# Loading and normalising the first token tiles in pieces, and feeding later tiles one by one, in a fused attention and feed-forward kernel

## Chip, cores and metric

The kernel runs on all 8 cores of one Trainium2 chip. The metric is the device time in microseconds of the slowest core for one launch. No data is exchanged between cores: each of the four batches is shared by two cores, one with the even and one with the odd token rows. The "own" rows of a core are the 1024 whose output it computes, the "other" rows are the 1024 that it needs for keys and values alone.

## The reference

```python
xn = _layernorm(x, axis=-1)                       # no scale, no shift; x is [4, 2048, 2048] float32
q = (xn @ Wq).reshape(B, T, 16, 128); k = xn @ Wk; v = xn @ Wv      # one head of keys and values
scores = einsum('bihd,bjd->bhij', q, k) / sqrt(128), causal
out = einsum('bhij,bjd->bihd', softmax(scores), v).reshape(B, T, 2048) @ Wo + bo
ffn = einsum('bsh,dh->bsd', silu(xn @ w_gate.T) * (xn @ w_up.T), w_down)    # hidden size 8192
return x + out + ffn
```

## The kernel before, in words

Each engine has a program written out by hand, and semaphores connect them. The phases are these.

**Layer norm and transposition.** A tile is 128 token rows by 2048 channels in float32, 1 MB. Own tile t (0 to 7) is loaded by one DMA of SP (line 329) into its place in `y_sb`, which later accumulates the output. On VectorE `moments(t)` waits until the whole tile has landed, issues four `bn_stats` of 512 columns each (line 714), `bn_aggr` (717) and the addition of epsilon (719). GpSimd's `rstd(t)` (379) makes the inverse root. VectorE's `shift(t)` (723) makes the bias. ScalarE's `normalise(t)` (605) writes the whole normalised tile as bf16 in one instruction. TensorE's `transposes(t)` (434) waits for all of it, then turns eight 128x128 blocks into one PSUM buffer and eight into a second. VectorE's `xnt_out(t)` (727) and ScalarE's `xnt_out(t)` (610) copy one half each into `xnT`, from which all projections read.

**Slots.** The feed-forward part and the query projections are cut into slots. A slot is 16 matmuls of 128x128 by 128x512 into one of four PSUM buffers (`ring`), that is one weight chunk (128 columns of a weight matrix, all 2048 channels) for one half of the own tokens (four tiles). Slots 0 to 7 take chunks 0 to 7 (gate and up by turns) with tiles 0 to 3, and slots 8 to 15 the same eight chunks with tiles 4 to 7. `group(j)` (504) does a whole slot, `part(j, lo, hi)` (489) does the columns of tiles lo to hi-1 of it and waits until both engines have copied out tile hi-1. `bank_free` (419) makes a slot wait until the slot four places before has left its buffer: a gate slot leaves through ScalarE's tanh (636) and VectorE's product (739), an up slot through VectorE's product (743), all named `after_group`.

**Order at the start, before.** TensorE: transposes 0, 1, 2; slot 0 for tiles 0 and 1; transposes 3; slot 0 for tiles 2 and 3; slots 1 to 5; transposes 4; slot 6; transposes 5; slot 7; slots 8 and 9 for tiles 4 and 5; transposes 6 and 7; slots 8 and 9 for tiles 6 and 7; slots 10 to 15, with the own keys and values (465, 472) behind slots 13 and 15; then the first down projection (554). Everything behind that is one long row of slots, down projections, output projections and attention bursts, and is not edited.

**Queues.** GpSimd starts the loads of the weight chunks (366), which convert float32 to bf16 on the way, between its `rstd` instructions: chunks 0 and 1 when tile 1 has landed, chunk 2 after `rstd(1)`, chunk 3 after `rstd(2)`, chunks 4 to 7 after `rstd(3)`. The keys' and values' weights `wkv` (398) follow `rstd(5)`, and the four loads of the first down weights (374) follow `rstd(7)`. SP starts own tiles 0 to 3 at once, tiles 4 and 5 when chunk 3 has landed, 6 and 7 when chunk 5 has, the first two other tiles (334) when `wkv` has.

## Time and profile before

| what | us |
|---|---|
| median of 3 runs | 1764.97 (1764.06 to 2065.5) |
| the profiled execution's own time | 1763.81 |
| its span, core by core | 1759.1 to 1762.1, the longest on core 2 |
| TensorE busy on core 2 | 1724 of the 1762 |
| mean granted TensorE clock | 0.998 to 0.999 of full speed on each core |

The span is from the first to the last instruction of a core, and the execution's own time is 1.7 us longer than the longest span. All rows are those of core 2, from the span's start, unless another core is named. "PE" is TensorE's matmuls, "PEld" its weight loads, "DVE" VectorE, "ACT" ScalarE, "POOL" GpSimd, and a "q" behind an engine is its sequencer, which starts DMAs. "Idle before" is the time in which an engine did nothing ahead of an instruction, with what ended it behind the arrow.

### The profile page before, as it was taken

Reading aid. Unit: us, or ns where it says so; the run is one execution under the profiler, and the core shown is the slowest. Engines: PE = TensorE matmul, PEld = TensorE weight load, DVE = VectorE, ACT = ScalarE, POOL = GpSimd, SP = SyncE. Lnnn points to the kernel's source line nnn. Section 1 sums busy time; section 2 is a strip of 40 time slices with the busy share of each in tenths; the row PEclk is TensorE's granted clock in tenths of the full one; section 3 lists DMA queues with packets and bytes.
Section 4 is the critical chain, followed back from the end, with each engine's and each line's share of the span. In section 5 each row is a group of like instructions: output and inputs, shape, how many; then the busy total and the mean of one; then the engine's idle time right before and its main releaser. Section 6 shows DMA issues by size and latency. Waiting matters only on the chain.

```text
span 1761.9 us, 25812 instructions; the slowest of 8 cores (1759.1 to 1762.1 us)
## 1 busy us (share of the span) xinstructions
PE 1724.3 (98%) x8784; PEld 833.9 (47%) x8784; DVE 1027.3 (58%) x1864; ACT 370.1 (21%) x726; POOL 128.5 (7%) x246
## 2 busy tenths in 40 slices
PE   5799999999999999999999999999999999999998
PEld 3455544444444444444444444444444444444443
DVE  3446444666556677467667575577666735555625
ACT  3313303222232211331221314311213110000000
POOL 1110100000000000001000000000000000000100
PEclk9999999999999999999999999999999999999999
DMA  9857455756576576478356574775565655533514
GB/s 208 200 87 154 97 95 74 123 92 103 98 111 112 87 115 106 68 117 136 71 85 116 84 124 80 113 115 97 82 98 99 105 107 96 96 59 61 96 26 191
DMA packets 190445, 184.23 MB, mean 105 GB/s; under 512 B 157808, under 2 KB 157936, under 8 KB 187120
## 3 DMA queue, kind: packets, MB, share of 16 engines
q0 software_dynamic: 32400, 118.50, 42.0%
q1 hardware_dynamic: 157632, 63.99, 17.4%
q8 instruction: 75, 1.23, 0.3%
q14 instruction: 50, 0.41, 0.1%
q10 hardware_dynamic: 288, 0.10, 0.0%
HBM read 254.90 MB, written 8.39 MB: 149 GB/s over the span
## 4 chain that ended last, share of the span: by engine, by line
PE 95%; DMA 3%; DVE 1%; ACT 0%; issue 0%; POOL 0%; SPq 0%; DVEq 0%; ACTq 0%; POOLq 0%
PE ring L504 54%; PE ring L554 31%; PE score L519 4%; PE avps L532 4%; DMA y_sb<-x_own 2%; DMA gu_ring<-wu_l 1%; DVE ln_st L714 1%; PE ring L489 0%; PE score L452 0%; PE score L456 0%; PE score L472 0%; PE score L465 0%; DVE stats L758 0%; ACT probs L655 0%; PE avps L434 0%
## 5 line engine op out<-in xcount | busy, mean ns | idle before, releaser
L504 PE MATMUL ring<-xnT,gu_ring 128*128 128x512 bf16 x4560 | 1020.0, 379 | 0.0
L504 PEld LDWEIGHTS ring<-xnT,gu_ring 128*128 128x128 bf16 x4560 | 444.9, 98 | 516.9 <-issue 1.4
L791 DVE TENSOR_TENSOR y_sb<-y_sb,ring 128x512 f32<-128x512 f32 x640 | 436.1, 687 | 107.6 <-PE ring L554 106.0
L554 PE MATMUL ring<-wd_sb,hact 128*128 128x512 bf16 x2048 | 444.8, 379 | 0.6 <-DVE y_sb L791 0.6
L554 PEld LDWEIGHTS ring<-wd_sb,hact 128*128 128x128 bf16 x2048 | 200.1, 98 | 242.6 <-issue 1.6
L655 ACT ACTIVATE probs<-score,stats 128x1024 bf16<-128x1024 f32 (+2 forms) x192 | 172.0, 896 | 588.6 <-DVE stats L755 588.6
L755 DVE TENSOR_REDUCE stats<-score 128x1 f32<-128x1024 f32 (+3 forms) x128 | 131.1, 1024 | 128.0 <-PE score L519 121.3
L752 DVE TENSOR_TENSOR score<-score,mask_sb 128x256 f32<-128x256 f32 x128 | 55.3, 432 | 197.7 <-PE score L519 197.7
L636 ACT ACTIVATE gated<-ring 128x512 f32<-128x512 f32 x128 | 76.3, 596 | 423.5 <-PE ring L504 418.8
L739 DVE SCALAR_TENSOR_TENSOR gated<-gated,ring 128x512 f32<-128x512 f32 x128 | 87.4, 683 | 124.0 <-ACT gated L636 124.0
L743 DVE SCALAR_TENSOR_TENSOR hact<-gated,ring 128x512 bf16<-128x512 f32 x128 | 87.6, 684 | 96.8 <-PE ring L504 96.2
L554 PE MATMUL ring<-wd_sb,qaT 128*128 128x512 bf16 x512 | 111.2, 379 | 0.0
L519 PE MATMUL score<-kT,qaT 128*128 128x512 bf16 (+1 forms) x320 | 93.5, 357 | 1.9 <-ACT probs L655 1.9
L366 POOL DMA_DIRECT2D gu_ring<-wg_l x64 | 34.3, 536 | 657.2 <-PE ring L504 584.2
L554 PEld LDWEIGHTS ring<-wd_sb,qaT 128*128 128x128 bf16 x512 | 50.1, 98 | 60.4
L532 PE MATMUL avps<-probsT,v_sb 128*128 128x256 bf16 x576 | 73.3, 273 | 0.1
L532 PEld LDWEIGHTS avps<-probsT,v_sb 128*128 128x128 bf16 x576 | 56.1, 98 | 16.6 <-issue 2.7
L758 DVE TENSOR_REDUCE stats<-score 128x1 f32<-128x256 f32 (+3 forms) x64 | 52.8, 825 | 6.6
L374 POOL DMA_DIRECT2D wd_sb<-wd_l x64 | 33.8, 529 | 293.0 <-PE ring L554 293.0
L519 PEld LDWEIGHTS score<-kT,qaT 128*128 128x128 bf16 x320 | 30.0, 98 | 43.3 <-issue 10.7
L366 POOL DMA_DIRECT2D gu_ring<-wu_l x64 | 33.9, 529 | 220.9 <-PE ring L504 176.9
L654 ACT ACTIVATE stats<-stats 128x1 f32<-128x1 f32 x64 | 18.9, 296 | 134.2 <-DVE stats L760 134.2
(64 smaller groups left out, 499.1 us busy)
## 6 DMA issues: line engine op xcount, KB each, us to landing
gu_ring<-wg_l POOLq DMA_DIRECT2D x64, 512.0 KB, 6.5
gu_ring<-wu_l POOLq DMA_DIRECT2D x64, 512.0 KB, 7.6
wd_sb<-wd_l POOLq DMA_DIRECT2D x64, 512.0 KB, 7.3
y_sb<-x_own SPq DMA_DIRECT2D x8, 1024.0 KB, 14.9
probsT<-x_oth SPq DMA_DIRECT2D x8, 1024.0 KB, 6.3
gu_ring<-wq_l POOLq DMA_DIRECT2D x16, 512.0 KB, 5.8
wd_sb<-wo_l POOLq DMA_DIRECT2D x16, 512.0 KB, 7.1
y<-y_sb SPq DMA_DIRECT2D x7, 1024.0 KB, 3.9
```

Of the source, the lines that this page charges most:

```text
L366: E.dma_start(out=gu_ring[:, n % N_CHUNK * 2048:(n % N_CHUNK + 1) * 2048], in_=chunk_src[n]).then_inc(d_gu[n % N_CHUNK], 16)
L504: mm = E.matmul(out, w[:, dc * 128:(dc + 1) * 128], xnT[:, dc * 1024 + th * 512: dc * 1024 + (th + 1) * 512], start=(dc == 0), stop=(dc == ...
L519: mm = E.matmul(score2[:, lo:hi], qa(sub.head, sub.tk), kT[:, sub.key0 + lo: sub.key0 + hi], start=True, stop=True)
L532: mm = E.matmul(avps[:, 0:256], v_sb[:, jt * 128:(jt + 1) * 128], pair_T(pair)[:, jt, :, :], start=(jt == 0), stop=(jt == n - 1))
L554: mm = E.matmul(out, lhs, wd_sb[:, es * 2048 + i * 512: es * 2048 + (i + 1) * 512], start=(i == 0), stop=(i == 3))
L636: E.activation(gated[:, (n - 1) % 2 * 512:((n - 1) % 2 + 1) * 512], ring[k % N_RING], AF.Tanh, scale=0.5).then_inc(a_tanh, 1)
L655: E.activation(prob(sub), score2[:, 0:sub.cols], AF.Exp, bias=negm(sub), accum_out=zsum(sub)).then_inc(a_exp, 1)
L739: E.scalar_tensor_tensor(buf, buf, 1.0, ring[k % N_RING], ALU.add, ALU.mult).then_inc(v_ring, 1)
L743: E.scalar_tensor_tensor(hact[:, hq * 1024 + th * 512: hq * 1024 + (th + 1) * 512], buf, 0.5, ring[k % N_RING], ALU.mult, ALU.mult).then_i ...
L752: E.tensor_add(diagonal, diagonal, mask_sb[:, :]).then_inc(v_mask, 1)
L755: E.reduce_max(negm(sub), score2[:, 0:sub.cols], axis=AX.X, negate=True).then_inc(v_max, 1)
L791: E.tensor_add(ysl, ysl, ring[k % N_RING]).then_inc(v_ring, 1)
```

## The change

Own tiles 0 to 3 are loaded in four DMAs each, of 512 columns (2 KB of each row, where one DMA brought 8 KB of each row), each with a semaphore of its own, so VectorE can take each quarter's `bn_stats` when that quarter is there. Every `normalise` becomes two instructions of 1024 columns, `a_xn` counts halves, and `transposes` waits for each half apart. VectorE's order for tiles 0 to 3 is written anew: one quarter of the next tile stands between `variance(t)` and `shift(t)`, then `xnt_out` of the tile two before, then the other quarters. On TensorE slot 1 is cut in two like slot 0 and stands between the halves of slot 0; `transposes(4)` stands behind slot 6 in place of slot 5, and `transposes(5)` to (7) stand between one-tile parts of slots 8 to 11. ScalarE's and VectorE's orders follow that. SP starts tile 4 when chunk 3 has landed, and tiles 5 to 7 when chunk 6 has. GpSimd starts `wkv` after `rstd(6)`.

```diff
--- before.py
+++ after.py
@@ -295,7 +295,8 @@
 
 
         d_const, d_bo, d_wkv = sem("d_const"), sem("d_bo"), sem("d_wkv")
-        d_own = [sem(f"d_own{t}") for t in range(NT)]
+        d_own = {t: sem(f"d_own{t}") for t in range(4, NT)}
+        d_first = [[sem(f"d_first{t}_{i}") for i in range(4)] for t in range(4)]
         d_oth = [sem("d_oth0"), sem("d_oth1")]
         d_gu = [sem(f"d_gu{i}") for i in range(N_CHUNK)]
         d_wd, d_out = sem("d_wd"), sem("d_out")
@@ -323,14 +324,19 @@
                 E.wait_ge(d_oth[t % 2], 16 * ((t - NT) // 2 + 1))
 
         def sync_program(E):
-            for t in range(NT):
-                if t >= 4:
-                    E.wait_ge(d_gu[3 + (t - 4) // 2 * 2], 16)
+
+            for t in range(4):
+                for i in range(4):
+                    E.dma_start(out=x_tile(t)[:, i * 512:(i + 1) * 512],
+                                in_=x_own_d[t * 128:(t + 1) * 128, i * 512:(i + 1) * 512]).then_inc(d_first[t][i], 16)
+
+            for t in range(4, NT):
+                E.wait_ge(d_gu[3 if t == 4 else 6], 16)
                 E.dma_start(out=x_tile(t), in_=x_own_d[t * 128:(t + 1) * 128, :]).then_inc(d_own[t], 16)
             E.wait_ge(d_wkv, 16)
             for t in range(NT, 2 * NT):
                 if t >= NT + 2:
-                    E.wait_ge(a_xn, t - 1)
+                    E.wait_ge(a_xn, 2 * (t - 1))
                 E.dma_start(out=x_tile(t), in_=x_oth_d[(t - NT) * 128:(t - NT + 1) * 128, :]).then_inc(d_oth[t % 2], 16)
             for sub in C.subs:
                 E.wait_ge(v_scale, sub.n + 1)
@@ -381,7 +387,7 @@
             E.memset(half_c[:, :], -0.5).then_inc(g_half, 1)
             E.wait_ge(g_half, 1)
             rstd(0)
-            E.wait_ge(d_own[1], 16)
+            E.wait_ge(d_first[1][3], 16)
             load_chunk(0)
             load_chunk(1)
             rstd(1)
@@ -395,8 +401,8 @@
             load_chunk(7)
             rstd(4)
             rstd(5)
+            rstd(6)
             E.dma_start(out=wkv_sb, in_=wkv_d).then_inc(d_wkv, 16)
-            rstd(6)
             rstd(7)
             for i in range(4):
                 load_back(0, i)
@@ -423,10 +429,10 @@
                 return ring[k % N_RING]
 
             def transposes(t):
-                E.wait_ge(a_xn, t + 1)
                 if t == 0:
                     E.wait_ge(d_const, 32)
                 for half in range(2):
+                    E.wait_ge(a_xn, 2 * t + half + 1)
                     if t >= 2:
                         E.wait_ge(a_xnt if half else v_xnt, t - 1 if t < NT else t)
                     for q8 in range(8):
@@ -570,21 +576,19 @@
             transposes(2)
             part(0, 0, 2)
             transposes(3)
+            part(1, 0, 2)
             part(0, 2, 4)
-            for j in range(1, 6):
+            part(1, 2, 4)
+            for j in range(2, 7):
                 group(j)
             transposes(4)
-            group(6)
-            transposes(5)
             group(7)
-            part(8, 4, 6)
-            part(9, 4, 6)
-            transposes(6)
-            transposes(7)
-            part(8, 6, 8)
-            part(9, 6, 8)
-            group(10)
-            group(11)
+            for t in range(4, NT):
+                for j in range(8, 11):
+                    part(j, t, t + 1)
+                if t + 1 < NT:
+                    transposes(t + 1)
+                part(11, t, t + 1)
             for j in range(12, 16):
                 slot(j)
             back("down", 0)
@@ -602,8 +606,10 @@
                 E.wait_ge(v_nmr, t + 1)
                 if t >= 4:
                     E.wait_ge(p_xnt, 2 * (t - 2 if t >= NT + 2 else t - 4) + 2)
-                E.activation(xn_nat(t), x_tile(t), AF.Identity,
-                             bias=ln(t, 29), scale=ln(t, 28)).then_inc(a_xn, 1)
+                for half in range(2):
+                    E.activation(xn_nat(t)[:, half * 1024:(half + 1) * 1024],
+                                 x_tile(t)[:, half * 1024:(half + 1) * 1024], AF.Identity,
+                                 bias=ln(t, 29), scale=ln(t, 28)).then_inc(a_xn, 1)
 
             def xnt_out(t):
                 E.wait_ge(p_xnt, 2 * t + 2)
@@ -675,14 +681,11 @@
             after_group(2)
             normalise(4)
             after_group(4)
-            normalise(5)
+            after_group(6)
             xnt_out(4)
-            normalise(6)
-            after_group(6)
-            xnt_out(5)
-            normalise(7)
-            xnt_out(6)
-            xnt_out(7)
+            for t in range(5, NT):
+                normalise(t)
+                xnt_out(t)
             after_group(8)
             after_group(10)
 
@@ -708,15 +711,25 @@
                 after_slot(j - 1)
 
         def vector_program(E):
+            def quarter(t, i):
+
+                E.wait_ge(d_first[t][i], 16)
+                bn = E.bn_stats(ln(t, i * 6, 6), x_tile(t)[:, i * 512:(i + 1) * 512])
+                if i == 3:
+                    bn.then_inc(v_st, 1)
+
+            def variance(t):
+                E.wait_ge(v_st, t + 1)
+                E.bn_aggr(ln(t, 25, 2), ln(t, 0, 24)).then_inc(v_agg, 1)
+                E.wait_ge(v_agg, t + 1)
+                E.tensor_scalar_add(ln(t, 27), ln(t, 26), 1.0e-5).then_inc(v_eps, 1)
+
             def moments(t):
                 x_landed(E, t)
                 for i in range(4):
                     bn = E.bn_stats(ln(t, i * 6, 6), x_tile(t)[:, i * 512:(i + 1) * 512])
                 bn.then_inc(v_st, 1)
-                E.wait_ge(v_st, t + 1)
-                E.bn_aggr(ln(t, 25, 2), ln(t, 0, 24)).then_inc(v_agg, 1)
-                E.wait_ge(v_agg, t + 1)
-                E.tensor_scalar_add(ln(t, 27), ln(t, 26), 1.0e-5).then_inc(v_eps, 1)
+                variance(t)
 
             def shift(t):
                 E.wait_ge(g_rstd, t + 1)
@@ -802,31 +815,41 @@
                 if j in C.bias_at:
                     bias(C.bias_at[j])
 
-            moments(0)
+            for i in range(4):
+                quarter(0, i)
+            variance(0)
+            quarter(1, 0)
             shift(0)
-            for t in range(3):
-                moments(t + 1)
-                xnt_out(t)
-                shift(t + 1)
+            quarter(1, 1)
+            quarter(1, 2)
+            quarter(1, 3)
+            variance(1)
+            for t in range(2, 4):
+                quarter(t, 0)
+                shift(t - 1)
+                xnt_out(t - 2)
+                quarter(t, 1)
+                quarter(t, 2)
+                quarter(t, 3)
+                variance(t)
+            xnt_out(2)
+            shift(3)
             xnt_out(3)
             for j in range(3):
                 after_group(j)
             moments(4)
+            after_group(3)
             shift(4)
-            after_group(3)
+            for j in range(4, 7):
+                after_group(j)
+            xnt_out(4)
             moments(5)
+            after_group(7)
             shift(5)
-            after_group(4)
-            moments(6)
-            shift(6)
-            after_group(5)
-            xnt_out(4)
-            moments(7)
-            shift(7)
-            after_group(6)
-            xnt_out(5)
-            after_group(7)
-            xnt_out(6)
+            for t in range(6, NT):
+                moments(t)
+                xnt_out(t - 1)
+                shift(t)
             xnt_out(7)
             for j in range(8, 12):
                 after_group(j)
```

## Rows read from the trace of the kernel before

**Rows 1.** Windows by stage of core 2: length, busy (count) of PE, PEld, DVE, ACT, POOL, clock, DMA share, GB/s.
```profile
0.00:15.80 15.80, 0.00 (x0) 0.03 (x1) 5.48 (x11) 3.58 (x3) 2.08 (x8) 1.00 0.84 235
15.80:33.36 17.56, 11.40 (x96) 9.65 (x97) 9.14 (x21) 9.98 (x7) 4.87 (x9) 1.00 1.03 181
33.36:50.63 17.27, 17.27 (x83) 7.84 (x81) 6.46 (x13) 3.73 (x4) 0.56 (x1) 1.00 1.01 246
50.63:77.31 26.68, 19.61 (x161) 13.70 (x160) 13.91 (x30) 11.12 (x10) 4.30 (x8) 0.94 0.83 175
77.31:112.09 34.78, 34.78 (x259) 19.69 (x257) 8.11 (x15) 5.54 (x7) 1.66 (x3) 1.00 0.54 122
112.09:1762.00 1649.91, 1641.12 (x8195) 783.23 (x8192) 983.47 (x1777) 335.44 (x696) 115.04 (x217) 1.00 0.58 100
```
**Rows 2.** Timeline of the first tiles: start us, length us, engine, line, operation, count, idle before.
```profile
9.23 2.47 DVE L714 BATCH_NORM_STATS2 ln_st<-y_sb 128x6 f32<-128x512 f32 x4 [9.23 <-DMA y_sb<-x_own]
...
13.15 0.21 DVE L723 TENSOR_SCALAR ln_st<-ln_st 128x1 f32<-128x1 f32 x1 [0.82 <-POOL ln_st L379]
...
13.46 2.09 ACT L605 ACTIVATE probs<-y_sb,ln_st 128x2048 bf16<-128x2048 f32 x1 [9.90 <-DVE ln_st L723]
...
15.80 1.01 PE L434 MATMUL turn<-id_sb,probs 128*128 128x128 bf16 x8 [15.80 <-ACT probs L605]
...
21.92 2.46 DVE L714 BATCH_NORM_STATS2 ln_st<-y_sb 128x6 f32<-128x512 f32 x4
...
26.11 3.37 PE L489 MATMUL ring<-xnT,gu_ring 128*128 128x256 bf16 x16
...
31.62 1.91 PE L489 MATMUL ring<-xnT,gu_ring 128*128 128x256 bf16 x16 [1.25 <-ACT xnT L610]
```
**Rows 3.** DMA issues, one window each: tiles 0, 3 and 4, chunks 0 and 6; last number: us to landing.
```profile
y_sb<-x_own SPq DMA_DIRECT2D x1, 1024.0 KB, 8.1
...
y_sb<-x_own SPq DMA_DIRECT2D x1, 1024.0 KB, 17.7
...
gu_ring<-wg_l POOLq DMA_DIRECT2D x1, 512.0 KB, 9.3
...
y_sb<-x_own SPq DMA_DIRECT2D x1, 1024.0 KB, 11.5
...
gu_ring<-wg_l POOLq DMA_DIRECT2D x1, 512.0 KB, 19.7
```
**Rows 4.** Chain of waits, the loads of chunk 3 and of tile 5: issue, us to landing.
```profile
21.42 10.67 DMA gu_ring<-wu_l
...
32.59 17.29 DMA y_sb<-x_own
```
**Rows 5.** Timeline of the tiles 4 to 7, columns as in rows 2.
```profile
56.75 1.05 PE L434 MATMUL score<-id_sb,probs 128*128 128x128 bf16 x16 [1.61 <-ACT probs L605]
...
65.45 5.32 PE L489 MATMUL ring<-xnT,gu_ring 128*128 128x256 bf16 x32 [4.19 <-DVE xnT L727]
...
73.82 3.65 PE L489 MATMUL ring<-xnT,gu_ring 128*128 128x256 bf16 x32 [1.27 <-ACT xnT L610]
...
94.58 3.74 PE L472 MATMUL score<-qaT,xnT 128*128 128x128 bf16 x64
```
**Rows 6.** Core 3, timeline of TensorE in the same stretch.
```profile
55.83 1.05 PE L434 MATMUL score<-id_sb,probs 128*128 128x128 bf16 x16 [2.13 <-ACT probs L605]
56.72 5.30 PE L504 MATMUL ring<-xnT,gu_ring 128*128 128x512 bf16 x16
```
**Rows 7.** DMA queues between 36 and 48 us: packets, MB, share of 16 engines' time.
```profile
q0 software_dynamic: 266, 0.97, 49.8%
q1 hardware_dynamic: 263, 2.02, 49.5%
```
**Rows 8.** The four 256 KB stores at the end; the queue from 1757 to 1759.4 us.
```profile
y<-y_sb SPq DMA_DIRECT2D x4, 256.0 KB, 3.7
...
q1 hardware_dynamic: 472, 0.87, 101.5%
```

## The prediction

> **What bounds the kernel now.** I read the windows by stage first. From 112.09 us to the end TensorE is busy for 1641 of 1650 us, so a microsecond won before that point is a microsecond of the whole, and nothing behind it is edited. Before it TensorE idles for the first 15.80 us, then for 6.2 of 17.6 us, not at all from 33.36 to 50.63, and for 7.1 of 26.7 us up to 77.31. Only these four stretches can give anything; a pass at full speed from 77.31 on stays as it is [rows 1].
>
> The timeline of the first tiles says what the idle is. Tile 0 is there at 9.23; statistics take 2.47 us, and with the inverse root the shift stands at 13.15; the normalisation of the whole tile begins at 13.46 and lasts 2.09 us, so the first transposition runs at 15.80, that is 6.6 us behind the landing. Slot 0 starts at 26.11 (its first half lasts 3.2 us: 16 matmuls of 256 columns at 0.2 us, twice the later price) and its second half waits 1.25 us for a copy [rows 2]. The DMA issues say that tile 0 lands at 1.07 + 8.1 = 9.2, tile 3 at 2.46 + 17.7 = 20.2 (3.7 us a tile), chunk 0 at 13.12 + 9.3 = 22.4, tile 4 at 32.17 + 11.5 = 43.7 and chunk 6 at 26.77 + 19.7 = 46.5 [rows 3]; chunk 3 lands at 32.1, tile 5 at 49.9 [rows 4]. Tile 3 lies there for 1.7 us before VectorE begins on it at 21.92 [rows 2], so VectorE's turn of 4.27 us a tile, not the DMA, sets tiles 1 to 3. In the second gap TensorE waits 1.61 us for tile 5's normalisation, 4.19 for tile 5's copy, which stands behind the statistics of tile 7 in VectorE's order, and 1.27 for tile 7's copy [rows 5].
>
> **The change, first stage (tiles 0 to 3).** I walk the new order on core 2 with the old durations. An eps is ready 1.3 us behind the last quarter's landing (one `bn_stats` of 0.7, aggregate and addition 0.6) where it took 3.1: tile 0's at 10.4 instead of 12.3. The inverse root's gap of 0.82 us [rows 2] is filled by a quarter of the next tile (0.62). VectorE's turn for tiles 1 to 3 is then 3.6, 4.3 and 4.3 us (four quarters 2.5, shift 0.2, copy 0.7, aggregate and rest 0.9), so eps stands at 14.0, 18.3 and 22.65 where tile 3's was at 25.0. Two halves of 1.07 us replace the normalisation; the instruction added costs ScalarE under 0.1 us a tile, beside a turn with 1 us to spare, and the first half lets eight transposes run 1 us sooner. Transposes 0 begin at 12.8 and transposes 2 end at 22.9; slot 0 starts there, 3.2 us earlier than before, if chunk 0 is there. It lands at 22.4 and its start is gated by tile 1's landing as before, so it fits with little to spare. Transposes 3 follow at 26.1; slot 1's first half (its chunk lands at about 25.6, three chunks in 9.7 us) covers the copies of tile 3 for which TensorE waited 1.25 us. Slots 0 and 1 are done at 32.3 instead of 36.8: 4.5 us ahead.
>
> The price is on the loads. SP issues sixteen DMAs instead of four; even at the 0.46 us from one issue to the next (tiles 0 to 3 start from 1.07 to 2.46) that gives 0.25 MB per 0.46 us, faster than the 3.7 us a tile moves. Rows of 2 KB are not seen on a load here. The nearest rows bound them: the stores at the end, also of 2 KB rows, took 472 packets and 0.87 MB in 2.4 us, 364 GB/s, which is no slower than the tile loads (0 us lost); but one such store took 3.7 us to land [rows 8], and sixteen landing singly would need 59 us, so tile 3 would come 39 us late. I take 0 us for the rate, as four stores overlapped in these rows.
>
> What I do charge is the sharing with the chunks. From 36 to 48 us the queue of the chunks moved 266 packets and that of the tiles 263, for half the time each: one row each by turns [rows 7]. A row of 2 KB then gets a quarter of the former bytes per turn. Chunk 0's data begin to move at about 17, when 43 of tile 3's rows (172 quarter rows) are left; at 0.5 us a pair on 16 engines these need 5.4 us instead of 2, so tile 3 lands at 23.6 instead of 20.2, eps 3 at 24.9, and slots 0 and 1 end at 34.0. The bounds are 0 and this 3.4 us; I take 3.4.
> The Trainium skill ("DMA: Bandwidth & Descriptors", section on queues, rings and completion order) says that each engine goes round the queues with work, a packet at a time, and that a packet is several descriptors; by that rule tile 3 would lose less than the 3.4 us, and the sum below is the same by either, because this wait is covered further on.
> The same page (section on measured bandwidth) has the rule to batch DMAs to 1 MiB or more, with a fixed 2 us for each; taken one by one, twelve more DMAs would be an estimated 24 us later by that page. The stores of rows 8 overlapped and speak against it; it is the third rival.
>
> **The change, second stage (tiles 4 to 7).** TensorE runs slots 2 to 6 from 34.0 to 51.3 at 3.46 us a slot; chunk 3 (32.1) is wanted at 37.5, chunk 6 at 47.8. Tile 4 keeps its place behind chunk 3 and lands at 43.7. Only it now shares with chunks 5 and 6, so chunk 6 lands at about 45.1 instead of 46.5, and tiles 5 to 7 start there. Tile 0, with nothing ahead of it, took 8.1 us [rows 3], tile 5 took 17.3 behind tile 4 and among four chunks [rows 4]; with chunk 7 alone beside it I take 8.1, so tile 5 lands at 53.2, and 3.7 us a tile later the others, at 56.9 and 60.6. That is 3.3 us later than before for tile 5 (49.9).
> On VectorE `moments(4)` runs at 43.8 to 46.9, `after_group(3)` and the shift until 47.8; ScalarE normalises until 50.1, which holds tanh of slot 4 and with it VectorE's slots 4 to 6 until 52.9 and tile 4's copy until 53.7. Transposes 4 run at 51.3, slot 7 until 55.7. `moments(5)` starts at 53.8, so the landing at 53.2 is in time. From here one tile's turn is VectorE's and ScalarE's: moments 3.1, copy 0.7, shift 0.3; tile 5 is normalised at 60.0, tiles 6 and 7 at 64.2 and 68.7. TensorE has 2.7 us of one-tile parts to put before each transposition and 0.9 behind it. It waits 1.4 us for tile 5 (0.8 and 0.6, by halves), then about 0.35 us at each of three copies, and ends the twelfth slot at 75.1. The landings have 0.6, 0.9 and 1.3 us in hand (wanted at 53.8, 57.8 and 61.9). If slots 0 and 1 had ended at 32.3 instead of 34.0, these waits would be longer and the end the same: VectorE's turn from `moments(5)` decides.
> Sixteen parts of 128 columns replace eight of 256 in slots 8 and 9 and whole slots 10 and 11. 64 such matmuls took 3.57 us from 94.58 where 64 at full width's price by column take 3.46 [rows 5], so the sixteen cost 0.4 us more; it is in the sum.
> Before, slots 10 and 11 ended at 84.2 (77.31 + 6.9). 84.2 - 75.1 = 9.1 us.
>
> **Behind it.** `wkv` starts at 61 instead of 53.7 and lands at about 70; it is wanted at 82 (slot 13). The down weights start at 66 and are wanted at 103. Tile 8 lands at about 84.5 and VectorE wants it at 83; behind its `moments` only slot 14's product waits, which TensorE ends at 92. SP's and GpSimd's later waits count TensorE's progress and move along. So 0 us.
>
> **Sum.** 1763.8 - 9.1 = 1754.7 on the profiled execution, which lies 1.2 us below the median shown; on the median's base 1755.9. I forecast 1755.5.
>
> **Rivals.** (a) *The clock falls at the new gaps, or tile 3 is later still.* On core 3 TensorE idled 2.13 us before transposes 5, and the slot after it took 5.30 us instead of 3.6 at the lower clock (1.2 GHz); on core 2 a similar gap of 1.61 us cost nothing but the 4.19 us gap did: 5.32 us for 3.45 us of work [rows 5, 6]. The new gap before transposes 5 is 1.4 us and that before transposes 3 is 1.4 us. Each drop costs 1.7 us, and a chunk or tile that is 2 us late adds to that: gain 4 to 6 us, 1759. For: chunk 0 has 0.5 us in hand and tiles 5 to 7 about 1 us. Against: before, each core paid one such drop too, and it is counted as gone.
> (b) *The second stage only swaps its waits.* Tiles 5 to 7 start 45 us in instead of 33 to 40. If tile 5 keeps the 17.3 us it had, it lands at 62.4, 8.6 us behind the 53.8, and all of the gain but 0.5 is spent: 1763.3. For: all stretches to 50 us show the DMA engines full [rows 1]. Against: what filled them was the same sixteen MB; with chunk 7 alone left there is less beside it.
> (c) *The small loads are slow, and the kernel loses.* If the sixteen quarters overlap little, tile 3 lands late. Up to 24 it costs nothing, beyond that 1 us each; the gain is gone at 33, that is when a tile needs 7.9 instead of 3.7 us. With each landing singly, at 59, it would be 26 us slower: 1790. A middle of 10 us a tile gives 1772. For: the 3.7 us to land 256 KB. Against: 364 GB/s at 2 KB rows [rows 8].
>
> **Chances.** Forecast (1753.5 to 1757.5) 0.6, (a) 0.25, (b) 0.08, (c) 0.07. The range takes the forecast with its errors and (a), and reaches to where (b) begins: 1752.5 to 1761.5; outside lie (b), (c) and some better cases. 2%, about what a measurement of this kernel can tell from no change, is 35 us: the forecast, (a), (b) and most of (c) lie within. Faster by over 2% would need more than all the idle ahead of 77 us and is left 0.01; slower by over 2% is the far end of (c), 0.01.
>
> **What would show it.** Right: first transposition at 12.8, eps 3 between 22.7 and 25, slot 0 at 22.9, no wait for copies between slots 0 and 1, VectorE without DMA waits before `moments(5)` to (7), down projection from about 103 instead of 112.09. Wrong: `bn_stats` of tile 3 waiting for its quarters past 24 (c), a wait on tile 5's DMA past 54 (b), a granted clock below 1 between 50 and 70 (a), or new idle of TensorE behind 103, of which I expect none.

## The result, and the profile after

| | us |
|---|---|
| before, median | 1764.76 |
| after, median | 1759.56 |
| ratio of after to before | 0.9973, interval 0.9964 to 0.9982 |
| profiled executions | 1763.81 before, 1759.81 after |

The kernel gained 5.2 us where 9.1 were reckoned. The time is inside the range (1752.5 to 1761.5) and within the 2% that a measurement of this kernel can tell from no change, but 4.1 us above the number named. Here and below, medians leave out the executions in which the cores of one die showed a lower granted clock.

Two of the spans, core by core, of the profiled execution after.

```profile
core 0: 1758.3 us, clock 0.999
...
core 2: 1754.7 us, clock 1.000
```

Core 2, on which the forecast was worked out, went from 1762.1 to 1754.7, by 7.4 us. But the time is that of the slowest core, and that is core 0 now, which went only from 1760.7 to 1758.3. (Which core is the slowest changes from one execution of the kernel after to the next: it was core 0, 4, 6 or 7, and core 2 in none.) So the views below are of both. The windows by stage, columns as in [rows 1], of core 0, cut at the first transposition, the end of slot 1, transposes 4, the start of slot 12 and the first down projection:

```profile
0.00:14.49 14.49, 0.00 (x0) 0.03 (x1) 5.48 (x11) 2.87 (x4) 1.29 (x7) 1.00 0.78 203
14.49:36.72 22.23, 16.43 (x129) 12.90 (x131) 10.58 (x23) 12.40 (x12) 5.67 (x11) 1.00 1.03 186
36.72:53.77 17.05, 17.00 (x79) 7.72 (x80) 5.17 (x10) 2.68 (x3) 0.56 (x1) 1.00 0.92 208
53.77:81.14 27.37, 23.80 (x337) 21.14 (x337) 15.69 (x32) 13.39 (x15) 4.31 (x8) 0.94 0.74 151
81.14:109.01 27.87, 27.77 (x223) 16.53 (x225) 7.13 (x13) 5.22 (x7) 1.67 (x3) 1.00 0.79 191
109.01:1758.00 1648.99, 1632.55 (x8033) 781.98 (x8190) 983.42 (x1777) 337.35 (x703) 114.85 (x217) 1.00 0.59 100
```

The same for core 2, its last three stages:

```profile
50.99:77.61 26.62, 22.27 (x336) 19.52 (x337) 15.59 (x31) 13.96 (x15) 4.31 (x8) 1.00 0.76 171
77.61:105.48 27.87, 27.87 (x228) 16.53 (x225) 7.13 (x13) 5.24 (x8) 1.67 (x3) 1.00 0.79 178
105.48:1755.00 1649.52, 1641.07 (x8195) 782.23 (x8192) 983.59 (x1777) 337.37 (x703) 114.84 (x217) 1.00 0.58 100
```

Behind the first down projection nothing changed: 1649.5 us on core 2 with 1641.07 busy, where it was 1649.91 with 1641.12 [rows 1]. (On core 0 some matmul records are missing, 8033 of 8195; the stretch is 1649.0 us long, the same.) From slot 12 to the down projection both cores take 27.87 us. On all eight cores the stretch behind it is 1648.6 to 1649.7 us long, before 1648.4 to 1650.2. So the whole difference, between kernels and between these two cores, lies ahead of slot 12. The first down projection starts at 105.48 on core 2 (112.09 before), at 109.01 on core 0 (111.44 before). Over the eight cores it starts between 105.5 and 109.0, where it was between 109.7 and 113.4.

The chain of waits of core 0 shows who sets that start (start us, length us, what; a DMA's length is from issue to landing).

```profile
8.27 10.40 DMA y_sb<-x_own
...
20.77 14.91 DMA gu_ring<-wu_l
...
35.75 11.56 DMA y_sb<-x_own
...
47.41 2.48 DVE ln_st L730 x4
...
52.83 1.23 ACT probs L610
...
57.32 2.39 DVE ln_st L730 x4
...
61.49 2.38 ACT probs L610 x2
...
64.11 0.61 PE score L440 x8
64.72 5.21 PE ring L495 x64
```

Read it from the bottom. The matmuls of slots 8 to 11 wait for tile 5's normalisation, that for its statistics at 57.3, these for VectorE's turn of tile 4, which begins when tile 4 lands at 47.3. Tile 4 was issued when chunk 3 had landed (35.7), and chunk 3 took 14.91 us from its issue at 20.77 where it took 10.67 from 21.42 [rows 4]. TensorE, busy from 36.72 to 53.77, is in none of this. Tile 4's own load takes 11.56 us, as before (11.5, [rows 3]). So chunk 3 was not issued late; it landed late.

The timeline of core 0 has the stages, columns as in [rows 2].

```profile
1.06 9.79 SPq L330 DMA_DIRECT2D y_sb<-x_own  x16
...
7.96 0.69 DVE L717 BATCH_NORM_STATS2 ln_st<-y_sb 128x6 f32<-128x512 f32 x1 [7.96 <-DMA y_sb<-x_own]
...
14.49 1.01 PE L440 MATMUL turn<-id_sb,probs 128*128 128x128 bf16 x8 [14.49 <-ACT probs L610]
...
25.75 0.69 DVE L717 BATCH_NORM_STATS2 ln_st<-y_sb 128x6 f32<-128x512 f32 x1 [2.48 <-DMA y_sb<-x_own]
...
26.19 3.57 PE L495 MATMUL ring<-xnT,gu_ring 128*128 128x256 bf16 x16 [1.33 <-DMA gu_ring<-wg_l]
...
31.26 5.40 PE L495 MATMUL ring<-xnT,gu_ring 128*128 128x256 bf16 x48
...
47.41 2.47 DVE L730 BATCH_NORM_STATS2 ln_st<-y_sb 128x6 f32<-128x512 f32 x4 [5.80 <-DMA y_sb<-x_own]
...
57.24 2.46 DVE L730 BATCH_NORM_STATS2 ln_st<-y_sb 128x6 f32<-128x512 f32 x4
...
62.98 0.61 PE L440 MATMUL score<-id_sb,probs 128*128 128x128 bf16 x8 [1.93 <-ACT probs L610]
...
64.11 0.61 PE L440 MATMUL score<-id_sb,probs 128*128 128x128 bf16 x8 [0.52 <-ACT probs L610]
...
64.55 5.37 PE L495 MATMUL ring<-xnT,gu_ring 128*128 128x128 bf16 x64
...
72.37 2.84 PE L495 MATMUL ring<-xnT,gu_ring 128*128 128x128 bf16 x48 [0.66 <-ACT xnT L616]
...
77.35 3.73 PE L495 MATMUL ring<-xnT,gu_ring 128*128 128x128 bf16 x64 [0.35 <-ACT xnT L616]
```

Four things are to be seen. SP needs 9.8 us to issue the sixteen loads, 0.4 us for the first ones and up to 0.74 later, where the prediction took 0.46 for each. That alone doesn't hold the loads back: by 9 us twelve quarters, 3.1 MB, had been issued and 1.03 MB had moved. The last quarter of tile 3 is waited for until 25.75, and chunk 0 until 26.19 (forecast: 23.6 and 22.4). VectorE waits for tile 4 for 5.80 us, but not for tile 5, whose load is in time. And behind waits of 1.93 and 0.52 us on tile 5, 64 matmuls take 5.37 us, where 64 of them took 3.73 further on: the lower clock, once, 1.6 us more. Of the eight cores it is seen on core 0 and, shorter, on core 4 (64 matmuls in 4.50 us). Core 2 has the same places earlier:

```profile
22.11 0.69 DVE L717 BATCH_NORM_STATS2 ln_st<-y_sb 128x6 f32<-128x512 f32 x1 [0.70 <-DMA y_sb<-x_own]
...
45.22 2.47 DVE L730 BATCH_NORM_STATS2 ln_st<-y_sb 128x6 f32<-128x512 f32 x4 [7.08 <-DMA y_sb<-x_own]
...
55.05 2.46 DVE L730 BATCH_NORM_STATS2 ln_st<-y_sb 128x6 f32<-128x512 f32 x4
```

The lower clock doesn't tell the slow cores from the others. From the start of tile 5's statistics to slot 12 core 0 takes 23.9 us, and cores 3, 5 and 7, at full clock, take 23.8 to 24.0; cores 1, 2 and 6 take 22.6 to 22.8. What cores 3, 5 and 7 have instead is idle time of 1.0 to 1.3 us inside a part, where the program waits for nothing. Core 3's:

```profile
74.29 0.83 PE L495 MATMUL ring<-xnT,gu_ring 128*128 128x128 bf16 x12 [1.04 <-issue]
```

One transfer of 16 KB of the queue that the profile calls "instruction" begins at 70.9 to 71.8 us on these three cores, and at 67.2 to 69.4 on the five without the gap. The two go together; that the one causes the other is not shown.

Why chunk 3 lands late is in the queues. Of core 0, the tiles' queue from 3 to 9 us (packets, MB, share of 16 engines' time), before:

```profile
q1 hardware_dynamic: 222, 1.69, 92.6%
```

and after, in the same stretch:

```profile
q1 hardware_dynamic: 475, 0.87, 80.1%
```

A packet is a row of its DMA, 8 KB before and 2 KB after. A row of a quarter of the length took 0.40 of the time of an old one (80.1/475 against 92.6/222), and the engines idled more (80.1% against 92.6% busy): 0.87 MB moved in place of 1.69. Between 9 and 15 us the same quarters moved 2.01 MB, more than the whole tiles' 1.65. All queues together had moved this much by 18 us, beside the landing of chunk 3:

| kernel, core | MB from 0 to 18 us | chunk 3 lands | tile 4 lands |
|---|---|---|---|
| before, 0 | 4.38 | 31.5 | 42.9 |
| before, 2 | 4.33 | 32.1 | 43.7 |
| after, 0 | 3.62 | 35.7 | 47.3 |
| after, 2 | 4.12 | 33.5 | 45.1 |

Core 0 is 0.7 MB behind core 2 before; the next 15 us move 2.8 MB in after (6.46 MB by 33 us), that is 190 GB/s, at which 0.7 MB are 3.7 us. Chunk 3 is 3.6 us later than on core 2 before, and tile 4, which starts on its landing, as much. Against core 0 itself before, the two are 4.2 and 4.4 us later.

Core 2 is the right one to set beside core 0 after, because the cores differ by pairs, 0 and 1, 2 and 3, and so on. All queues together, MB from 3 to 9 us:

| kernel | the slower core of each pair | the faster | both together |
|---|---|---|---|
| before | 1.50 to 1.54 | 1.74 to 1.78 | 3.3 |
| whole loads (below) | 1.45 to 1.52 | 1.75 to 1.77 | 3.2 to 3.3 |
| halves (below) | 1.03 to 1.20 | 1.62 to 1.71 | 2.7 to 2.9 |
| after | 0.97 to 1.16 | 1.22 to 1.40 | 2.3 to 2.4 |

Which of the two is the slower changes from kernel to kernel (core 2 before, core 0 after), but each pair has one (cores 4 and 5 after hardly differ, 1.16 and 1.22). So the small loads cost every pair 0.9 MB by 9 us, and that a core is slow early is in part nothing but its turn. What the two share is not shown.

The theory after this result is that of the loads (L in the expectations): the small loads cost 2 to 4 us on the slowest core, and tile 4 carries them to the end, one for one. Its rivals put the missing microseconds elsewhere, whatever the loads: on VectorE's and ScalarE's turns in the second stage, with the halves; or on the lower clock behind the gap at tile 5.

### The profile page after: what moved, and what is told of

The parts are those of the page before. It is cut to its first block, busy times and chain, and to the rows that moved or that the text cites. A ratio compares the mean times of both kernels' runs of the same rounds, so it can differ in the third digit from the quotient of the medians.

```text
span 1758.3 us, 26084 instructions; the slowest of 8 cores (1754.7 to 1758.3 us)
## 1 busy us (share of the span) xinstructions
PE 1717.5 (98%) x8796; PEld 840.3 (48%) x8960; DVE 1027.5 (58%) x1864; ACT 373.9 (21%) x742; POOL 128.3 (7%) x246
## 4 chain that ended last, share of the span: by engine, by line
PE 93%; DMA 2%; DVE 2%; issue 1%; ACT 1%; SPq 0%; POOL 0%; DVEq 0%; ACTq 0%; POOLq 0%
PE ring L510 53%; PE ring L560 31%; PE score L525 4%; PE avps L538 3%; DMA y_sb<-x_own 1%; DMA gu_ring<-wu_l 1%; PE ring L495 1%; PE score L458 0%; PE score L462 0%; PE score L478 0%; PE score L471 0%; DVE stats L771 0%; SPq L330 0%; ACT probs L661 0%; DVE ln_st L730 0%
## 5 line engine op out<-in xcount | busy, mean ns | idle before, releaser
L510 PE MATMUL ring<-xnT,gu_ring 128*128 128x512 bf16 x4415 | 999.9, 379 | 5.0
L510 PEld LDWEIGHTS ring<-xnT,gu_ring 128*128 128x128 bf16 x4512 | 439.5, 98 | 512.2 <-issue 1.0
L804 DVE TENSOR_TENSOR y_sb<-y_sb,ring 128x512 f32<-128x512 f32 x640 | 435.6, 687 | 107.5 <-PE ring L560 106.0
L768 DVE TENSOR_REDUCE stats<-score 128x1 f32<-128x1024 f32 (+3 forms) x128 | 131.1, 1024 | 128.8 <-PE score L525 122.1
L560 PE MATMUL ring<-wd_sb,qaT 128*128 128x512 bf16 x500 | 110.5, 379 | 0.6
L771 DVE TENSOR_REDUCE stats<-score 128x1 f32<-128x256 f32 (+3 forms) x64 | 52.8, 825 | 6.6
```

Of the source, the lines that this page charges most:

```text
L510: mm = E.matmul(out, w[:, dc * 128:(dc + 1) * 128], xnT[:, dc * 1024 + th * 512: dc * 1024 + (th + 1) * 512], start=(dc == 0), stop=(dc == ...
L560: mm = E.matmul(out, lhs, wd_sb[:, es * 2048 + i * 512: es * 2048 + (i + 1) * 512], start=(i == 0), stop=(i == 3))
L768: E.reduce_max(negm(sub), score2[:, 0:sub.cols], axis=AX.X, negate=True).then_inc(v_max, 1)
L804: E.tensor_add(ysl, ysl, ring[k % N_RING]).then_inc(v_ring, 1)
```

## The experiments

Except where said otherwise, each is an edit of the kernel after. "Down" is the start of the first down projection over the cores.

**Whole loads.** The four quarter loads become one again; each of VectorE's quarters waits for the whole tile, and all else stays.

```diff
-                for i in range(4):
-                    E.dma_start(out=x_tile(t)[:, i * 512:(i + 1) * 512], ...).then_inc(d_first[t][i], 16)
+                E.dma_start(out=x_tile(t), in_=x_own_d[t * 128:(t + 1) * 128, :]).then_inc(d_first[t][0], 16)
```

> The changed kernel with own tiles 0 to 3 loaded whole again (8 KB rows, one DMA each); all else as changed, so the statistics of a tile start when all of it is there. Theory L (the 2 KB rows slow the loads in the first 16 us, chunk 3 and with it tile 4 land 1 to 4 us later, and VectorE's second stage starts about 10 us behind tile 4's landing): tile 3 lands at 19 to 21 again, tile 4 at 42.5 to 44.7, the down projection of the slowest core starts at about 106.5 instead of 109.0, time 1757. Rival S (only the turns between the two queues hold tile 3 back; the bytes moved in all are the same): chunk 3 and tile 4 land as in the changed kernel, 33.5 to 35.8 and 45 to 47.5, and the time stays at 1759.6. Rival H (what is missing is lost in the halves and one-tile parts): also 1759.6, or 1760 to 1761, because tile 0's statistics end 1 us later.

Measured: 1757.21, ratio to before 0.9959 (0.9944 to 0.9973), 2.4 us faster than the kernel after, and not one of its times (1756.7 to 1757.4) reaches the lowest of that kernel (1759.0). Down 103.2 to 106.3. On core 0, two rows of its timeline (line numbers are those of each run's own kernel):

```profile
34.80 17.21 PE L508 MATMUL ring<-xnT,gu_ring 128*128 128x512 bf16 x78
43.53 2.47 DVE L728 BATCH_NORM_STATS2 ln_st<-y_sb 128x6 f32<-128x512 f32 x4 [3.85 <-DMA y_sb<-x_own]
```

By 18 us 4.29 MB had moved on this core, chunk 3 (issued at 20.91, as late as in the kernel after) landed after 11.2 us, tile 4 at 43.4. VectorE begins on it 3.9 us sooner than in the kernel after. The loss by the loads is 2.4 us in the whole, so the theory of the loads stands; the lower clock and the turns are left the rest. The slowest core here, 3, still has 64 matmuls of tile 5 at the lower clock (4.96 us for 3.73) and a gap of 0.79 us inside a part.

**Quarter loads alone, in the kernel before.** Only the loads of tiles 0 to 3 are cut and each `bn_stats` waits for its quarter.

```diff
                 for i in range(4):
+                    if t < 4:
+                        E.wait_ge(d_first[t][i], 16)
                     bn = E.bn_stats(ln(t, i * 6, 6), x_tile(t)[:, i * 512:(i + 1) * 512])
```

> The kernel before with one part of the change: own tiles 0 to 3 in four loads each, and each bn_stats waiting for its quarter alone; VectorE's order, whole normalisations and the second stage stay. Theory L: tile 4 lands 1 to 4 us later than before, tile 0's statistics end up to 1 us earlier; TensorE has no wait for tile 4 before (it lands 7 us ahead of its transposes), but tiles 5 to 7 follow the chunks, so the time is 1765 to 1768, not faster. Rival S: tile 3 late by up to 3 us, tile 4 as before, 1764 to 1766. The forecast's own step (eps 1.8 us earlier for each tile): 1763.

Measured: 1767.5, 1.0018 (1.0007 to 1.0028), 2.8 us slower than before. The same price without the rest of the change: on cores 0 to 3 tile 4 landed at 44.7 to 45.9, before at 42.5 to 44.7.

**The second stage alone.** The kernel before with the order of slots 1 to 11, the gates of tiles 4 to 7 and `wkv` of the kernel after, whole loads, whole normalisations, and its own first stage.

```diff
-            part(8, 4, 6)
-            part(9, 4, 6)
-            transposes(6)
-            transposes(7)
...
+            for t in range(4, NT):
+                for j in range(8, 11):
+                    part(j, t, t + 1)
+                if t + 1 < NT:
+                    transposes(t + 1)
+                part(11, t, t + 1)
```

> The kernel before with the second stage of the change alone: TensorE's, ScalarE's and VectorE's order for tiles 4 to 7, slots 8 to 11 in one-tile parts, the gates of tiles 5 to 7 and of the keys' and values' weights; first stage, whole loads and whole normalisations as before. If the second stage carries the gain (VectorE's chain behind tile 4 sets the end, and the first stage's lead is covered): 1756 to 1759. If first and second stage add up as 4.5 and 4.6 us: 1760.4. If the gain is the first stage's alone: 1765.

Measured: 1757.85, 0.9963 (0.9949 to 0.9976), down 105.0 to 107.1. By itself it gains 6.9 us, and is faster than the whole change (its slowest time, 1758.4, is below the lowest with the change, 1759.0).

**The first stage alone.** The whole-load kernel with the second stage of the kernel before: what is left of the change is VectorE's order for tiles 0 to 3, the halves, and slot 1 cut in two.

```diff
-                E.wait_ge(d_gu[3 if t == 4 else 6], 16)
+                E.wait_ge(d_gu[3 + (t - 4) // 2 * 2], 16)
...
+            transposes(5)
+            group(7)
+            part(8, 4, 6)
+            part(9, 4, 6)
```

> The first stage of the change alone, with whole loads: VectorE's order for tiles 0 to 3, normalisation by halves, slot 1 cut and put between the halves of slot 0; tiles 4 to 7 in the order and with the gates of before. Theory C (the first stage's lead is covered by the landings of tiles 4 to 7 and by the statistics behind them): slots 0 and 1 end 2 to 4 us earlier than before, but TensorE waits as much longer for tiles 4 to 7, and the time is 1763 to 1765. Rival A (the stages add up): 1764.9 less 3 to 4.5, that is 1760.5 to 1762.

Measured: 1765.07, 1.0004 (0.9994 to 1.0013), down 110.5 to 113.2. Slots 0 and 1 end near 33 us in place of 36.8, and TensorE gives the 3.8 us back further on. Core 1's timeline shows where:

```profile
48.66 0.61 PE L438 MATMUL turn<-id_sb,probs 128*128 128x128 bf16 x8 [1.69 <-ACT probs L612]
...
50.23 5.30 PE L508 MATMUL ring<-xnT,gu_ring 128*128 128x512 bf16 x16
...
65.04 6.41 PE L493 MATMUL ring<-xnT,gu_ring 128*128 128x256 bf16 x32 [4.86 <-DVE xnT L745]
```

It now waits for tile 4, whose load didn't move, and it waits 4.86 us for tile 5's copy where it waited 4.19 [rows 5]; both waits are followed by matmuls at the lower clock. The lead of the first stage is worth nothing as long as tile 4 comes when it did. The prediction had this lead covered in the new second stage; it is covered in the old one too.

**Blocks of rows.** Sixteen loads again, but each of 32 rows of 8 KB.

```diff
-                    E.dma_start(out=x_tile(t)[:, i * 512:(i + 1) * 512],
+                    E.dma_start(out=x_tile(t)[i * 32:(i + 1) * 32, :],
```

> The changed kernel with the sixteen loads cut the other way: 32 token rows of 8 KB each in place of 128 rows of 2 KB; VectorE waits for all four of a tile. As many DMAs and as many bytes each. If short rows are what slows the loads: landings as with whole loads (tile 3 at 19 to 21, chunk 3 at 31 to 33), time 1757. If it is the number of DMAs: tile 3 at 22 to 25.6 and chunk 3 at 33.5 to 35.8 as in the changed kernel, time 1760 to 1761.

Measured: 1760.97, 0.9980 (0.9969 to 0.9990), 1.4 us above the kernel after. Down 107.2 to 110.3, chunk 3 at 35.0 to 36.3. Core 0's queue of the tiles from 9 to 15 us:

```profile
q1 hardware_dynamic: 240, 1.31, 101.8%
```

That is 219 GB/s with the engines full, where whole loads moved 1.79 MB (298 GB/s) in the same stretch. 3.43 MB had moved by 18 us, less than with quarters of columns, so of the ways of cutting tried here it is the worst. It was meant to part the number of DMAs from the length of rows, and it doesn't: it changes a third thing, since each load now writes 32 neighbouring partitions where all others write 128.
The Trainium skill ("DMA: Bandwidth & Descriptors", sections on where 436 GB/s comes from and on the descriptor swizzle) gives SBUF 16 ports with 435.2 GB/s together and has partitions 0 to 31 written through eight of them; eight ports are an estimated 218 GB/s by that page. The row agrees, 219, but no run here moved the same rows to other partitions, so this is argued and not shown.

**Halves of columns.** Two DMAs of 1024 columns to a tile.

```diff
-                for i in range(4):
-                    E.dma_start(out=x_tile(t)[:, i * 512:(i + 1) * 512], ...
+                for i in range(2):
+                    E.dma_start(out=x_tile(t)[:, i * 1024:(i + 1) * 1024], ...
```

> The changed kernel with tiles 0 to 3 loaded in two DMAs each (1024 columns, 4 KB of each row) in place of four; bn_stats waits by halves. If each further DMA costs the loads time: between whole loads (1757.2; tile 3 at 19.5 to 21, chunk 3 at 32) and quarters (1759.6; 22 to 25.6, 33.5 to 35.8), that is tile 3 at 20 to 22.5, chunk 3 at 32 to 33.5, 1757.5 to 1758.5. If 4 KB rows cost nothing, as the chunks' do not: 1756.5 to 1757.2, with tile 0's first transposes 0.5 to 1 us earlier than with whole loads.

Measured: 1759.0, 0.9968 (0.9953 to 0.9982), between whole and quarter loads, but nearer the quarters than expected. Its cores differ as those of the kernel after do: on core 2 4.33 MB had moved by 18 us and chunk 3 landed at 31.9; on core 0 3.85 MB, and chunk 3 landed at 35.7. Bytes moved early and the landing of chunk 3 go together on both.

**Quarters for tile 0 alone.** Tiles 1 to 3 are whole.

```diff
-                for i in range(4):
+                n = 4 if t == 0 else 1
+                for i in range(n):
```

> The changed kernel with tile 0 alone in quarters and tiles 1 to 3 whole: three further DMAs instead of twelve. If the lead of the first stage is covered later: 1757.2 as with whole loads, or up to 0.6 us more for the three DMAs, though tile 0's statistics end up to 1 us earlier. If the first stage's lead counts: 1756.2 or less.

Measured: two executions only, 1757.46 and 1758.57, so no ratio. Down 104.0 to 108.1. Both are above the slowest with whole loads, 1757.36. From 3 to 9 us a pair of cores moved 2.3 to 2.4 MB, as little as with all sixteen quarters, so the early loss is there with the first tile's four; by 18 us 4.06 to 4.44 MB had moved, and most of it was made good. On two executions it can only be said that the early first quarter gives no gain.

**Normalisation whole again,** on top of whole loads.

```diff
-                for half in range(2):
-                    E.activation(xn_nat(t)[:, half * 1024:(half + 1) * 1024], ...
+                E.activation(xn_nat(t), x_tile(t), AF.Identity,
```

> The changed kernel with whole loads (as in the first experiment, 1757.2) and with whole normalisations again, for all sixteen tiles; transposes wait for the whole tile. If the halves help, the first transposes start 0.9 us later and the time is 1758. If they only shift time (two halves take 2.37 us where one instruction takes 2.09, and the copy behind them waits): within 0.5 us of 1757.2.

Measured: 1757.29 against 1757.21 with halves. The halves are worth nothing that can be measured, and cost nothing. Eight transposes run a microsecond sooner, but the copies and the next tile's turn behind them wait for ScalarE's end, and two halves take it 2.37 us where one instruction took 2.09 [rows 2]. TensorE's waits from tile 5 to tile 7 come to 2.7 us either way: 0.78, 0.52, 0.35, 0.66 and 0.35 on core 2 with halves, 1.63 and three times 0.36 on core 1 without.

**The old gates for tiles 4 to 7,** on top of whole loads.

```diff
-                E.wait_ge(d_gu[3 if t == 4 else 6], 16)
+                E.wait_ge(d_gu[3 + (t - 4) // 2 * 2], 16)
```

> The changed kernel with whole loads and with the gates of before for tiles 4 to 7 (tiles 4 and 5 when chunk 3 has landed, 6 and 7 when chunk 5 has). Tile 5 lands at about 50 instead of 53, chunks 6 and 7 at 46 and 52.5 instead of 45 and 48. If tile 5's landing held the second stage (the forecast's second rival): faster than 1757.2 by 0.5 to 1 us. If VectorE's chain behind tile 4 holds it: the same, or 0.5 to 1 us slower where slot 7 now waits for chunk 7.

Measured: 1756.97 (1756.96, 1756.97 and 1759.72), 0.9963 (0.9948 to 0.9977), no difference from the new gates that three executions can show. Tile 5 landed at 49.0 to 50.3, in the mean over the cores 2.5 us sooner than with the new gates (50.3 to 53.9), and its statistics still began at 52.8 to 54.4. Core 2's timeline shows the one price of the old gates, a wait for a chunk, and that it didn't matter:

```profile
53.54 3.62 PE L508 MATMUL ring<-xnT,gu_ring 128*128 128x512 bf16 x16 [1.26 <-DMA gu_ring<-wu_l]
53.58 2.46 DVE L728 BATCH_NORM_STATS2 ln_st<-y_sb 128x6 f32<-128x512 f32 x4
```

So tile 5's landing, the place of rival (b), decides nothing with either set of gates.

**Two tiles at a time.** Whole loads, and slots 8 to 11 fed in two steps instead of four.

```diff
-            for t in range(4, NT):
-                for j in range(8, 11):
-                    part(j, t, t + 1)
...
+            transposes(5)
+            for j in range(8, 12):
+                part(j, 4, 6)
+            transposes(6)
+            transposes(7)
+            for j in range(8, 12):
+                part(j, 6, 8)
```

> The changed kernel with whole loads, where slots 8 to 11 take tiles 4 and 5 together and then 6 and 7 together, TensorE's transposes 5 behind slot 7 and 6 and 7 between the two; VectorE's and ScalarE's orders and all gates as changed. It takes away the one-tile feeding alone. If the one-tile parts carry the second stage's gain: TensorE waits from slot 7's end (54.5) to tile 5's transposes at 59 and its copy at 62, then for tile 7's copy, and slot 12 starts about 79 to 80 instead of 75 to 77.5: 1759.5 to 1761. If VectorE's and ScalarE's order (each tile's normalisation and copy ahead of the next) carries it: 1757 to 1758.

Measured: 1768.15, 1.0020 (1.0008 to 1.0031), down from 114.9 on: 11 us slower than whole loads alone, where 2 to 4 were expected. Core 3's timeline:

```profile
59.76 2.14 PE L438 MATMUL score<-id_sb,probs 128*128 128x128 bf16 x16 [3.46 <-ACT probs L609]
...
63.15 8.69 PE L493 MATMUL ring<-xnT,gu_ring 128*128 128x256 bf16 x64 [1.25 <-ACT xnT L615]
...
75.53 0.61 PE L438 MATMUL score<-id_sb,v_sb 128*128 128x128 bf16 x8 [2.80 <-ACT v_sb L609]
```

The waits are 3.46, 1.25, 2.80, 0.52 and 1.25 us, 9.3 in all, where the one-tile order has 2.7 on core 0 with whole loads. Missed were two things. ScalarE normalises tile 7 only behind the copy of tile 6, and that waits for TensorE, which here runs the four parts of tiles 4 and 5 first: hence the 2.80. And the waits bring the lower clock: 64 matmuls of 256 columns in 8.69 us, where 32 took 3.65 [rows 5]. So the run doesn't price the one-tile feeding by itself: two-tile feeding with the new orders of ScalarE and VectorE takes 1768.2, and two-tile feeding with the old orders, the kernel before, took 1764.8. What it shows is that the feeding and the two orders belong together, as in the run with the second stage alone.

**Tiles 4 and 5 sooner.** On top of whole loads tile 4 starts when chunk 2 has landed, tile 5 when chunk 5 has, and `moments(5)` goes ahead of slot 6's product and of tile 4's copy.

```diff
-                E.wait_ge(d_gu[3 if t == 4 else 6], 16)
+                E.wait_ge(d_gu[{4: 2, 5: 5}.get(t, 6)], 16)
...
+            after_group(4)
+            after_group(5)
+            moments(5)
+            after_group(6)
+            xnt_out(4)
+            shift(5)
+            after_group(7)
```

> The changed kernel with whole loads, tile 4 started when chunk 2 has landed and tile 5 when chunk 5 has, tiles 6 and 7 as changed, and tile 5's moments ahead of slot 6's product and tile 4's copy in VectorE's order. If VectorE's chain behind tile 4 sets the end: tile 4's statistics at 40 to 41.5, tile 5's at 49.5 to 51 instead of 53.5, the down projection 1.5 to 2.5 us earlier, 1755 to 1756. If the DMA engines set it (tile 7, the sixteenth megabyte, lands at 58 to 59 whatever the order, and its statistics follow at 58.5 to 62): the gain is under 1 us, 1756.5 to 1757.5.

Measured: 1755.96, 0.9948 (0.9935 to 0.9962), down 101.6 to 106.0. All its times (1754.4 to 1756.5) are below those with whole loads alone. Tile 4's statistics began at 39.4 to 42.0 and the start of the chain moved, but tile 5 landed at 50.2 to 53.5 and VectorE waited 2.0 to 2.9 us for it; on core 4:

```profile
53.56 2.47 DVE L728 BATCH_NORM_STATS2 ln_st<-y_sb 128x6 f32<-128x512 f32 x4 [2.87 <-DMA y_sb<-x_own]
```

Here its landing does decide when the chain goes on. The gates and VectorE's order were changed together, so the 1.3 us are the price of both.

**Tile 5 behind chunk 4,** otherwise the same.

```diff
-                E.wait_ge(d_gu[{4: 2, 5: 5}.get(t, 6)], 16)
+                E.wait_ge(d_gu[{4: 2, 5: 4}.get(t, 6)], 16)
```

> The fastest kernel so far (1756.0: whole loads, tile 4 behind chunk 2, tile 5 behind chunk 5, tile 5's moments earlier in VectorE's order) with tile 5 started behind chunk 4. There tile 5 landed at 52.5 to 53.5 and VectorE waited up to 2.9 us for it. Now it lands at 48 to 50 and its statistics start at about 50.5, but chunks 6 and 7 come at 46.5 to 48 and 51.5 to 53 and slots 6 and 7 may wait for them. If VectorE's start on tile 5 is what ends last: down projection 1 to 2 us earlier, 1754 to 1755.5. If the DMA engines are: within 0.5 us of 1756.0, tile 7 at 57.5 to 58.5 as before.

Measured: 1755.59 (three executions, 1753.76 to 1756.64), 0.9947 (0.9929 to 0.9964). In the profiled execution, the fastest of the three, the down projection starts at 101.5 to 103.1 and tile 5 lands at 47.6 to 50.0. The kernel is 9.2 us below before and 4.0 below the kernel after, but its times overlap those of the run above, so a gain by tile 5's gate alone is not shown. The chain of waits of its slowest core, 5, has no load behind tile 3's:

```profile
2.44 18.39 DMA y_sb<-x_own
...
23.31 1.01 PE turn L438 x8
...
34.94 17.27 PE ring L508 x80
...
56.55 2.68 PE ring L493 x48
...
60.22 1.02 ACT xnT L614
...
75.38 6.91 PE ring L508 x32
```

From 23.31 on it is TensorE with three copies of ScalarE of 1.02 us between: 27.6 of the 29 us from 50 to 79 are busy, at full clock. In this version a sooner end of the first stage ought to count; that was not tried.

## Why the prediction was right and wrong

**Where the gain lies: right.** Nothing new idles behind the first down projection, on any core. The first stage's lead is covered (first stage alone: +0.6 us against the kernel before in the same series, within its interval of no change; on top of the second stage it gives 0.6, from 1757.85 to 1757.21), the new second stage brings the gain (alone: -6.9 us), and the chain that decides is VectorE's from `moments(5)`, which in turn starts from tile 4.

**The walk of the first stage: right but for its loads.** The first transposition ran at 13.25 on core 2 and at 14.49 on core 0 for the 12.8 forecast. With whole loads slots 0 and 1 ended at 33.0 to 35.0, a little behind the 32.3.

**"I take 0 us for the rate": the step that failed.** Its bounds were 0 and a landing of tile 3 at 59, and the value came from the four stores at the end, 364 GB/s [rows 8]. Between 9 and 15 us the quarters did run at 335 GB/s, so the row was a fair model of that stretch. It was none of the stretches before and behind: by 18 us core 0 was 0.7 MB short, and the two comparisons put the price at 2.4 us (whole against quarter loads) and 2.8 us (quarter loads alone). Worse than the size was the place. The working followed the loss only to tile 3, where it is covered, and left chunk 3 at 32.1 and tile 4 at 43.7. But bytes that are late are late for all that is queued behind them. Chunk 3 landed at 33.5 to 35.7, tile 4 at 45.1 to 47.3, and VectorE's chain, uncovered by the prediction's own reasoning, starts on tile 4.
The Trainium skill ("DMA: Bandwidth & Descriptors", section on measured bandwidth) has the rule to batch transfers to 1 MiB or more. This case's runs agree with its direction: quarters, halves and blocks of rows all came out above whole loads. The 24 us estimated from its fixed cost did not come: DMAs queued one behind the other overlapped, and the price of the twelve further DMAs is 2.4 us.

**The turn-taking: right in sum by luck, not as a rule.** Tile 3 was put at 23.6. It landed at 21.8 to 22.0 on cores 1, 2, 4 and 6, at 24.4 on core 5 and at 25.2 to 25.7 on 0, 3 and 7; the 23.6 lies between the two groups and fits neither. One row each by turns doesn't describe them all. On core 2 between 18 and 21 us the queues moved

```profile
q0 software_dynamic: 97, 0.37, 76.7%
q1 hardware_dynamic: 148, 0.26, 30.8%
```

that is three quarter rows to two of the chunks' rows. The lateness of tile 3 costs nothing of itself, as said.

**The second stage: right in kind, 1.3 us short.** On core 2 tile 4 was 1.4 us late and tile 5's statistics began at 55.05, 1.3 behind the forecast 53.8: the load's error handed on. Slot 12 started at 77.61 for 75.1, 2.5 late, so 1.2 us more were lost in the feeding. TensorE's waits from tile 5 on add to 3.8 us where 2.45 were reckoned: 1.93 and 0.52 at tile 5, 0.36, 0.66 and 0.35 at the copies. Another 0.30 and 0.52 fall on tile 4. The 0.52 is the step that the halves bring: a half takes 1.13 us and not 1.07, its eight transposes 0.61, and TensorE stands in between. It is no loss of itself, as the run with whole normalisations was as fast. What is left of the 1.7 us between 1757.2 with whole loads and the 1755.5 forecast lies between the cores: there core 2 starts its down projection at 104.1, 1 us behind the forecast 103, and the slowest at 106.3. Of the 1755.5 itself, 0.4 has no term: the prediction's own sum gives 1755.9. On core 2 tiles 5 to 7 landed at 51.8, 54.8 and 58.2, sooner than the 53.2, 56.9 and 60.6; on core 0 at 56.0, 58.8 and 61.2, and VectorE had no wait for them on either.

**Which core is the slowest** was not asked. The forecast walked core 2, which gained 6.6 us at the down projection; cores 0 and 3, where the small loads were slowest, gained 2.4 and 1.0. The maximum over the cores fell by 4.4. A change whose price differs by core has to be summed on the core that it hits hardest; here that is the slower core of a pair, and core 2 had been one before and was not after.

**The rivals.** (a) gave 1759 and is the nearest to what came; it should have had more than 0.25. Both its parts are there on the slowest core: chunk 3 and tile 4 3.7 us late, and one stretch at the lower clock, 5.37 us for 64 matmuls at tile 5. Core 2 had no such stretch in the same place, and cores 3, 5 and 7 lost as much by the gap inside a part, which no rival named; so that (a)'s number fits is partly luck. (b) is refuted by the kernel after itself, where tile 5 landed at 51.8 to 56.0 and not at 62.4, and by the old gates. (c) has the right mechanism, small loads that are slow, at a fourth of the loss it needed.

**Open.** Why a row of a quarter tile is so slow in the first 9 us, and what the two cores of a pair share: no run tells it. The slow stretch falls in the time in which SP still issues loads (until 10.9 us on core 0), and no run parts the two. Nor do they part the number of DMAs from the length of rows, as the blocks of long rows changed the partitions too. Also open are why the gap of about 2 us at tile 5 was followed by the lower clock on core 0 and not on core 2, and what the gap inside a part is.

## What to carry to other kernels

Where the DMA engines are full, splitting a load to have its first piece sooner is paid by whatever is last in the queue: follow the loss in bytes through every gate behind it, to the transfer that the critical chain starts on. Where a chain of copies and statistics feeds TensorE, plan the feeding and the orders of the engines in that chain together: one tile's work between two waits gained 6.9 us with them, and two tiles' work cost 11 us with the orders made for one. Once that chain binds, starting its first loads sooner (here tiles 4 and 5, with VectorE's order) gave 1.3 us, and the whole first stage 0.6. Sum the price on the slowest core, not on the one whose trace is at hand.
